# Patch columns copied by ScalarE into adjacent buffers, and patch matmuls over 128 rows

## The chip, the cores and the metric

The kernel runs on one core of a Trainium2 chip. The metric is device microseconds of one launch. Before the change it is 2998.12 us, the median of 3 runs (2997.93 to 2998.35).

## What is computed

64 images of 3x224x224 are cut into 8x8 patches of 3x28x28, and each patch becomes a token by a linear layer (2352 inputs to 128). Ahead of the 64 patch tokens stands a class token; behind them stand 77 text tokens, whose tree positional encoding is computed from 64x77 integers. So each image has a sequence of 142 tokens of width 128. One attention block with 16 heads (causal) and one mixture of 16 routed and 2 shared experts follow, each behind a layer norm and with a residual.

```
patches = X.reshape(B, C, 8, 28, 8, 28).transpose(0, 2, 4, 1, 3, 5).reshape(B, 64, 2352)
h = concat([cls, patches @ W.T + b]) * pos_embed      # then the text tokens behind
h = h + attn(layernorm(h));  h = h + ffn(layernorm(h))
```

## The kernel before, in words

Every engine has its own program; semaphores order them. The program runs in stages: a setup (weights are loaded, transposed and folded), the patch and tree stage, layer norm 1, attention, layer norm 2 with the gate, the shared experts with the dispatch, the routed experts, and the combination.

The change is in the patch and tree stage, with two lines of the setup. The stage has 8 turns. A turn handles two chunks (`u` = 0, 1) of 4 images. SyncE (`patch_sp`) loads a chunk into `x_tile[u]` with 12 DMAs: a partition is one (channel, row inside the patch), 84 in all, and along the partition lie 4 images x 8 patch rows x 224 pixels. The 28 pixels that one patch has in that row lie side by side, so the pixels at column offset `k` of all 256 patches lie 28 elements (112 bytes) apart. `x_tile` and the weights `patch_wT` are declared with 96 rows (`PE_ROWS`), of which rows 84 to 95 hold zeros; GpSimd writes them in `setup_pool` (L167 and L169, 32 partitions each).

TensorE (`patch_part`) takes a chunk with 28 float32 matmuls, one for each `k`, that add up in one PSUM bank: weights 96x128, moving operand 96x256 read with the step of 28 elements. Each float32 matmul is two MATMUL records in the profile. `patch_mm[u]` counts the finished chunks; it frees `x_tile[u]` for the next load and lets VectorE (`patch_out`) add bias and position into `hT`.

The tree encoding is interleaved: a turn has 56 patch matmuls in 7 parts of 8, and after each of the first six parts `tree_pe` does one level of the tree for two groups of 4 images (bf16 matmuls of 77 rows, L379 and L383). VectorE (L425, L426) and ScalarE (L444, one copy for each group) take the results of a level out of PSUM, and the matmuls of the next level wait for both (`tree_ev`, `tree_pw`). At the end of the turn there is a transpose (L390). The order on TensorE is thus written out by hand: part, level, part, level.

After the stage, `fill_pool` fills a part of `region` with zeros (it lies where `x_tile[0]` was), and SyncE (`weights_sp`) writes it to DRAM and loads the expert weights.

Of the kernel before, what the change touches and what calls it, by code (L numbers as in the profile page):

```python
# [19 lines left out]
IMAGES, CHANNELS, SIDE = 64, 3, 224  # L20
GRID, PATCH = 8, 28
D = 128
PATCHES = GRID * GRID
# [1 line left out]
SEQ = 1 + PATCHES + TEXT  # L25
TOKENS = IMAGES * SEQ
ROWS = CHANNELS * PATCH
PE_ROWS = 96
END_TOKEN = 2
HEADS, HD = 16, 32  # L30
QUADS, QH = 4, 4
# [20 lines left out]
TREE_LEVELS = 6  # L52


def build(nc, x, x_txt, tok_W, tok_b, tok_cls, tok_pos, txt_p, Wl, bl, Wq, Wk, Wv, Wo, bo,
          gate_w, re_w1, re_b1, re_w2, re_b2, se_w1, se_b1, se_w2, se_b2, out):
    ctx = ExitStack()
    with ctx:
        def sb(name, shape, dt=F32):
            return ctx.enter_context(nc.sbuf_tensor(name, shape, dt))  # L60

        def sem(name):
            return ctx.enter_context(nc.semaphore(name))

        bank = [ctx.enter_context(nc.psum_tensor(f"bank{i}", [128, 512], F32)) for i in range(8)]
# [5 lines left out]
        W_ELEMS = ALL_EXPERTS * EW  # L71
        patch_wT = xT[0:PE_ROWS, 5000:5000 + PATCH * D].rearrange("r (k d) -> r k d", k=PATCH)
        region = sb("region", [128, W_ELEMS])
# [17 lines left out]

        CHUNK_IMAGES = 4
        XT = CHUNK_IMAGES * GRID * SIDE
        x_tile = [region[0:PE_ROWS, u * XT:(u + 1) * XT] for u in range(2)]
        o = 2 * XT
        wl_sb = region[:, o:o + HEADS * D].rearrange("p (h i) -> p h i", h=HEADS)
        o += HEADS * D
# [9 lines left out]
        zero_rows = sem("zero_rows")  # L107
        setup_mm = sem("setup_mm")
        setup_ev = sem("setup_ev")
        fold_mm = sem("fold_mm")  # L110
# [4 lines left out]
        def settle(eng):  # L115

            eng.sem_inc(passed, 1)
# [36 lines left out]
        def setup_pool(pool):  # L154

            nc.gpsimd.memset(ident[:, :], 0.0).then_inc(pool_const, 1)
            pool.wait_ge(pool_const, 1)
            nc.gpsimd.affine_select(out=ident[:, :], in_=ident[:, :], compare_op=ALU.not_equal, fill=1.0,
                                    base=0, pattern=[[-1, 128]], channel_multiplier=1).then_inc(pool_const, 1)
            nc.gpsimd.memset(mean_of[:, :], 1.0 / D).then_inc(pool_const, 1)  # L160
            nc.gpsimd.memset(eps_col[:, :], LN_EPS).then_inc(pool_const, 1)
            pool.wait_ge(pool_const, 4)
            nc.gpsimd.tensor_copy(identb[:, :], ident[:, :]).then_inc(pool_const, 1)
            nc.gpsimd.tensor_tensor(centre[:, :], ident[:, :], mean_of[:, :], ALU.subtract).then_inc(pool_const, 1)

            pool.wait_ge(pool_const, POOL_CONST)
            nc.gpsimd.memset(xT[64:PE_ROWS, 5000:5000 + PATCH * D], 0.0).then_inc(zero_rows, 1)  # L167
            pool.wait_ge(zero_rows, 1)
            nc.gpsimd.memset(region[64:PE_ROWS, 0:2 * XT], 0.0).then_inc(zero_rows, 1)  # L169
            pool.wait_ge(zero_rows, 2)  # L170
        POOL_CONST = 6


# [99 lines left out]
        wk = [0]  # L273

        def carve(n, parts=128):
            a = work[0:parts, wk[0]:wk[0] + n]
            wk[0] += n
            return a
# [15 lines left out]
        SW = TEXT + 128 + 1  # L294
        seq_t = [carve(HALF * SW // 2, TEXT).bitcast(BF16).rearrange("p (b c) -> p b c", c=SW) for _ in range(2)]
        par_t = [carve(HALF * 78 // 2, TEXT).bitcast(BF16).rearrange("p (b c) -> p b c", c=78) for _ in range(2)]
        tree_bc = xT[0:TEXT, 0:IMAGES * TEXT].bitcast(BF16).rearrange("p (k b t) -> p k b t", k=2, t=TEXT)
        tree_dram = nc.dram_tensor("tree_dram", (2, IMAGES, TEXT), BF16, kind="Internal").ap()

# [137 lines left out]
                                            posc[:, 1:2], None, ALU.mult).then_inc(tree_h[u], 1)  # L437

        def tree_act(act):
            with act.Fori(0, IMAGES // (2 * HALF)) as i:  # L440
                for lv in range(TREE_LEVELS - 1):
                    for u in range(2):
                        act.wait_ge(tree_mm[u], i * 7 + lv + 1)
                        nc.scalar.copy(par_t[u][:, :, 0:TEXT],  # L444
                                       bank[2 * u + 1][0:TEXT, 0:HALF * TEXT].rearrange("p (b t) -> p b t", b=HALF)).then_inc(tree_pw[u], 1)


        CHUNKS = IMAGES // CHUNK_IMAGES
        assert CHUNKS // 2 == TURNS_1
        CP = CHUNK_IMAGES * PATCHES  # L450
        x_in = [sem(f"x_in{u}") for u in range(2)]
        patch_mm = [sem(f"patch_mm{u}") for u in range(2)]
        patch_ev = [sem(f"patch_ev{u}") for u in range(2)]
        x_v = x.rearrange("b c (g r) w -> b c r g w", r=PATCH)

        def patch_sp(sp):
            def load(u, b0):
                for b in range(CHUNK_IMAGES):
                    for c in range(CHANNELS):
                        sp.dma_start(x_tile[u][c * PATCH:(c + 1) * PATCH, b * GRID * SIDE:(b + 1) * GRID * SIDE],  # L460
                                     x_v[bass.ds(b0 + b, 1), c, :, :, :]).then_inc(x_in[u], 16)
            sp.wait_ge(zero_rows, 2)
            for u in range(2):
                load(u, u * CHUNK_IMAGES)
            with sp.Fori(1, CHUNKS // 2) as i:
                for u in range(2):
                    sp.wait_ge(patch_mm[u], i)
                    load(u, i * (2 * CHUNK_IMAGES) + u * CHUNK_IMAGES)

        PARTS = TREE_LEVELS + 1  # L470
# [2 lines left out]
        def patch_part(pe, i, part):  # L473
            for n in range(part * PART, (part + 1) * PART):
                u, k = divmod(n, PATCH)
                if k == 0:
                    pe.wait_ge(x_in[u], (i + 1) * (16 * CHANNELS * CHUNK_IMAGES))
                    pe.wait_ge(patch_ev[u], i + 1)
                    settle(pe)
                xv = x_tile[u].rearrange("r (n k) -> r k n", k=PATCH)  # L480
                ins = nc.tensor.matmul(bank[4 + u][:, 0:CP], patch_wT[:, k, :], xv[:, k, :],  # L481
                                       start=(k == 0), stop=(k == PATCH - 1))
                if k == PATCH - 1:
                    ins.then_inc(patch_mm[u], 1)

        def patch_dve(dve):

            dve.sem_inc(patch_ev[0], 1)
            dve.sem_inc(patch_ev[1], 1)
            nc.vector.tensor_copy(hT_img[:, :, 0:1].rearrange("p b s -> p (b s)"),  # L490
                                  posc[:, 0:1].to_broadcast([D, IMAGES])).then_inc(cls_done, 1)

        def patch_out(dve, i, u):
            dve.wait_ge(patch_mm[u], i + 1)
            nc.vector.scalar_tensor_tensor(
                hT_img[:, bass.ds(i * (2 * CHUNK_IMAGES) + u * CHUNK_IMAGES, CHUNK_IMAGES), 1:1 + PATCHES],
                bank[4 + u][:, 0:CP].rearrange("p (b t) -> p b t", b=CHUNK_IMAGES), patch_b[:, :],
                posT[:, 1:1 + PATCHES].unsqueeze(1).to_broadcast([D, CHUNK_IMAGES, PATCHES]),
                ALU.add, ALU.mult).then_inc(patch_ev[u], 1)
# [8 lines left out]

        def fill_pool(pool):

            for u in range(2):
                pool.wait_ge(patch_mm[u], CHUNKS // 2)
            nc.gpsimd.memset(fill, 0.0).then_inc(fill_ready, 1)
            pool.wait_ge(fill_ready, 1)
            nc.gpsimd.iota(fill.bitcast(I32)[:, :, D], pattern=[[1, FT]], base=ASSIGNED,
                           channel_multiplier=FT).then_inc(fill_ready, 1)

        def fill_sp(sp):
            sp.wait_ge(fill_ready, 2)
            rows = slot_rows[0:SLOTS, :].rearrange("(f p j) c -> f p j c", p=128, j=FT)  # L520
            for f in range(FILLS):
                sp.dma_start(rows[f, :, :, :], fill).then_inc(fill_out, 16)
            sp.wait_ge(fill_out, 16 * FILLS)
# [459 lines left out]
            return w[:, HIDDEN + k * 128:HIDDEN + (k + 1) * 128]  # L983

        def weights_sp(sp):
            for u in range(2):
                sp.wait_ge(patch_mm[u], CHUNKS // 2)
            sp.wait_ge(fold_mm, QUADS + 3)
            fill_sp(sp)
            for e in range(ALL_EXPERTS):  # L990
                if e == LATE:
                    sp.wait_ge(o_mm, IMAGES + 1)
                got = early_w if e < LATE else late_w
                w1, w2 = (se_w1[e, :, :], se_w2[e, :, :]) if e < SHARED else (re_w1[e - SHARED, :, :], re_w2[e - SHARED, :, :])
                sp.dma_start(expert_w[:, e, 0:HIDDEN], w1).then_inc(got, 16)
                sp.dma_start(expert_w[:, e, HIDDEN:2 * HIDDEN].rearrange("p (k h) -> p k h", k=FB),
                             w2.rearrange("(k p) h -> p k h", p=128)).then_inc(got, 16)
# [503 lines left out]
        @block.sync  # L1501
        def _(sp):
            setup_loads(sp)
            tree_sp(sp)
            patch_sp(sp)
            weights_sp(sp)
            routed_sp(sp)
            final_sp(sp)
# [81 lines left out]
```

## Time and profile before

| | |
|---|---|
| median of 3 runs | 2998.12 us |
| the profiled execution's own time | 2995.95 us |
| its span, first to last instruction | 2993.9 us |
| busy over the span: TensorE, VectorE, ScalarE, GpSimd | 89%, 56%, 41%, 33% |
| mean granted clock of TensorE | 0.851 of full speed |
| patch and tree stage on TensorE | from 54.6 us to about 533.5 us |
| line of the patch matmul (L481) in the chain that ended last | 14% of the span |

The span lacks some 2 us of the execution's own time. TensorE's clock has two levels, 1.2 and 2.4 GHz; 0.5 and 1.0 in the profile's column PEclk are these two, and a value between them is a stretch that had both. PE is TensorE's matmuls, PEld its weight loads, DVE VectorE, ACT ScalarE, POOL GpSimd, SP SyncE, SPq SyncE's queue of DMA issues.

### The profile page before, as it was taken

What the parts mean: (1) busy time and instruction counts of PE and PEld (TensorE: products, weight loads), DVE (VectorE), ACT (ScalarE), POOL (GpSimd) and SP (SyncE); (2) the same over time, 40 slices, a digit from 0 to 9 for tenths busy, and PEclk for the clock granted to TensorE, in tenths of its full rate; (3) what the DMA queues carried; (4) which work ended last, traced back from release to release, by engine and by line L of the source; (5) the groups of instructions that cost most, each with busy time, mean ns of one, the idle gap of its engine ahead of it and who ended that gap; (6) DMA issues with size and microseconds to landing.
All of it is one profiled execution on the core that took longest, in us unless ns stands there. A gap on an engine that the chain in (4) does not pass through costs nothing.

```text
span 2993.9 us, 68034 instructions
## 1 busy us (share of the span) xinstructions
PE 2671.3 (89%) x21259; PEld 2145.9 (72%) x21389; DVE 1671.7 (56%) x4475; ACT 1239.9 (41%) x4592; POOL 980.0 (33%) x1272
## 2 busy tenths in 40 slices
PE   4999999779999999999999983578777999999999
PEld 3666666457777777777777752466667999999976
DVE  4111111677777777777777778522225555555557
ACT  0010000445555555555555551344444555555520
POOL 3000000223223222232222320477775555555510
PEclk6555555689999999999999975799998999999965
DMA  6343432810000000000000010011112222222245
GB/s 131 76 85 77 84 76 53 317 43 0 0 0 0 0 0 0 0 0 0 0 0 0 0 35 1 27 53 52 52 51 59 68 67 66 68 67 67 67 155 178
DMA packets 149409, 155.31 MB, mean 52 GB/s; under 512 B 25456, under 2 KB 125612, under 8 KB 147052
## 3 DMA queue, kind: packets, MB, share of 16 engines
q1 hardware_dynamic: 130310, 116.26, 14.9%
q0 software_dynamic: 19072, 38.72, 4.0%
q8 instruction: 13, 0.21, 0.0%
q14 instruction: 14, 0.11, 0.0%
HBM read 91.47 MB, written 63.43 MB: 52 GB/s over the span
## 4 chain that ended last, share of the span: by engine, by line
PE 72%; DVE 9%; issue 8%; POOL 7%; DMA 2%; ACT 1%; SPq 0%; DVEq 0%; POOLq 0%; ACTq 0%
PE bank L481 14%; PE bank L1323 10%; PE bank L1342 9%; PE bank L669 7%; POOL slot_rows L1270 7%; PE bank L657 5%; PE bank L706 4%; PE bank L663 4%; PE bank L698 3%; PE bank L785 3%; DVE work L587 2%; PE bank L717 2%; PE bank L1438 2%; PE bank L1436 1%; DMA slot_rows<-work 1%
## 5 line engine op out<-in xcount | busy, mean ns | idle before, releaser
L821 ACT ACTIVATE work<-bank,work 128x128 f32<-128x128 f32 x1028 | 363.5, 367 | 295.1 <-DVE work L880 295.1
L1352 ACT ACTIVATE xT<-bank,xT 128x128 f32<-128x128 f32 x1200 | 342.4, 369 | 265.8 <-PE bank L1323 265.7
L481 PE MATMUL bank<-region,xT 96*128 96x256 f32 x896 | 436.2, 656 | 14.7 <-DMA region<-in_x_dram 14.7
L1399 POOL DMA_INDIRECT routed_rows<-xT x300 | 323.2, 1077 | 275.5 <-DVE xT L1386 192.7
L795 POOL TENSOR_SCALAR region<-work,head_rows 128x512 f32<-128x512 f32 x260 | 178.9, 688 | 660.9 <-DVE work L872 660.9
L481 PEld LDWEIGHTS bank<-region,xT 96*128 96x128 f32 x896 | 274.6, 314 | 135.2 <-issue 127.7
L1363 DVE COPY xT<-region 128x1028 f32 x302 | 212.1, 702 | 244.2 <-issue 146.9
L1270 POOL DMA_INDIRECT slot_rows<-work x288 | 276.4, 960 | 183.9 <-DVE work L1255 107.6
L1323 PE MATMUL bank<-xT 128*128 128x128 f32 x2408 | 335.3, 282 | 0.0
L1342 PE MATMUL bank<-xT 128*128 128x128 f32 x2400 | 316.9, 274 | 0.0
L1323 PEld LDWEIGHTS bank<-xT 128*128 128x128 f32 x2408 | 292.8, 192 | 15.0 <-DVE xT L1369 3.5
L1342 PEld LDWEIGHTS bank<-xT 128*128 128x128 f32 x2400 | 292.1, 192 | 0.0
L669 PE MATMUL bank<-work,region 128*128 128x128 f32 x2064 | 272.0, 275 | 9.2 <-POOL region L796 2.5
L669 PEld LDWEIGHTS bank<-work,region 128*128 128x128 f32 x2064 | 271.0, 192 | 9.6
L444 ACT CAST work<-bank 77x308 bf16<-77x308 f32 x80 | 33.1, 414 | 473.4 <-PE bank L383 470.4
L923 DVE COPY work<-bank 128x512 f32<-128x512 f32 x256 | 173.7, 679 | 72.5 <-PE bank L706 72.5
L821 ACT ACTIVATION_READ_ACCUMULATOR work<-bank,work 128x1 f32 x1028 | 210.9, 205 | 0.0
L425 DVE CAST work<-bank 77x308 bf16<-77x308 f32 x80 | 38.2, 477 | 300.7 <-PE bank L383 300.7
L1253 DVE COPY work<-bank 128x512 f32<-128x512 f32 x72 | 49.8, 692 | 275.9 <-DMA slot_rows<-work 273.3
L880 DVE TENSOR_REDUCE work<-bank 128x4 f32<-128x512 f32 x258 | 176.1, 683 | 29.5 <-PE bank L669 29.5
L706 PEld LDWEIGHTS bank<-ident,work 128*128 128x128 f32 x1024 | 116.6, 141 | 101.0 <-DVE work L890 67.3
L890 DVE TENSOR_TENSOR work<-work 128x512 f32<-128x512 f32 x257 | 177.9, 692 | 8.8
(235 smaller groups left out, 4559.9 us busy)
## 6 DMA issues: line engine op xcount, KB each, us to landing
region<-in_x_dram SPq DMA_DIRECT2D x192, 196.0 KB
slot_rows<-region SPq DMA_DIRECT2D x16, 1225.5 KB, 19.8
xT<-slot_rows SPq DMA_DIRECT2D x302, 64.5 KB, 1.8
xT<-routed_rows SPq DMA_DIRECT2D x17, 1024.0 KB, 5.6
region<-in_L_ffn_re_w_dram SPq DMA_DIRECT2D x32, 256.0 KB, 5.7
routed_rows<-xT POOLq DMA_INDIRECT x300, 2.7
slot_rows<-work POOLq DMA_INDIRECT x288, 2.3
out_dram<-xT SPq DMA_DIRECT2D x17, 256.0 KB, 2.4
```

The costliest lines, as they stand in the source:

```text
L481: ins = nc.tensor.matmul(bank[4 + u][:, 0:CP], patch_wT[:, k, :], xv[:, k, :], start=(k == 0), stop=(k == PATCH - 1))
L669: last = nc.tensor.matmul(bank[g % 2][:, h * MAIN:(h + 1) * MAIN], qz[u][:, g, h, 0:MAIN], qk[u][:, QUADS + g, 0:MAIN], start=False, stop= ...
L706: last = nc.tensor.transpose(bank[2 + g % 2][:, h * MAIN:(h + 1) * MAIN], probs[g % 2][:, h * MAIN:(h + 1) * MAIN], ident[:, :])
L795: nc.gpsimd.tensor_scalar(qz[u][:, :, h, :], qk[u][:, 0:QUADS, 0:MAIN], head_rows[:, h:h + 1], 0.0, ALU.mult, ALU.add).then_inc(qz_ready, 1)
L821: nc.scalar.activation(probs[g % 2][:, h * MAIN:(h + 1) * MAIN], bank[g % 2][:, h * MAIN:(h + 1) * MAIN], ACT.Exp, bias=nmax[u][:, n:n + 1 ...
L890: nc.vector.tensor_tensor(p, p, r.unsqueeze(2).to_broadcast([128, QH, MAIN]), ALU.mult).then_inc(norm_done, 1)
L1270: nc.gpsimd.indirect_dma_start(slot_rows, bass.IndirectOffsetOnAxis(ap=send_to[a][:, k:k + 1], axis=0), send[a][:, k, :], None).then_inc(s ...
L1323: last = nc.tensor.matmul(bank[2 + c % 2][:, k * 128:(k + 1) * 128], w1_blocks(tile_w[c % 3], k), slot_xT[c % 2], start=True, stop=True)
L1342: last = nc.tensor.matmul(bank[4 + u % 2][:, 0:D], act_r[u % 2][:, k, :], w2_blocks(tile_w[u % 3], k), start=(k == 0), stop=(k == FB - 1))
L1352: nc.scalar.activation(act_r[u % 2][:, k, :], bank[2 + u % 2][:, k * 128:(k + 1) * 128], ACT.Gelu, bias=tile_w[u % 3][:, 2 * HIDDEN + k:2 ...
L1363: nc.vector.tensor_copy(tile_w[c % 3].unsqueeze(1), expert_w[:, bass.ds(e, 1), :]).then_inc(w_ready, 1)
L1399: nc.gpsimd.indirect_dma_start(routed_rows, bass.IndirectOffsetOnAxis(ap=y_to[u], axis=0), y_row[u], None).then_inc(y_sent[u], 16)
```

## The change

ScalarE now copies the pixels before TensorE reads them. A copy takes 7 of the 28 column offsets of a chunk (`KG` = 7, a group) from `x_tile[u]` and writes them to `x_cols[g]`, `[k, n]`, so that the 256 columns of one patch matmul lie side by side. A copy has 84 rows of 7 x 256 = 1792 elements; its read steps 28 elements. There are 4 groups in a chunk, 8 in a turn, and 4 buffers `x_cols`, two in `region` behind the x tiles, where the attention weights lay, and two in `work`. They have 128 rows, as `patch_wT` has now; GpSimd zeroes rows 64 to 127 of the buffers once, after the weights' folding has ended (`fold_mm`), and the zeroing of the x tiles goes. The patch matmul reads 128 rows with adjacent columns.

In a turn ScalarE copies groups 0 and 1, then after the two tree copies of levels 0 to 4 the groups 2 to 6, and then group 7. A copy waits until TensorE has finished the group four before it (`cols_mm`), and a chunk's first copy for the chunk's load. TensorE waits for the copy of a group (`cols_ev`) at its first matmul. A load of the next chunk now waits for the chunk's four copies, and no longer for its 28 matmuls. SyncE's first loads no longer wait for the zeros.

```diff
-PE_ROWS = 96
+PE_ROWS = 128
...
-        x_tile = [region[0:PE_ROWS, u * XT:(u + 1) * XT] for u in range(2)]
+        x_tile = [region[0:ROWS, u * XT:(u + 1) * XT] for u in range(2)]
+        KG = 7
+        GROUPS = PATCH // KG
+        GX = KG * CHUNK_IMAGES * PATCHES
...
-            pool.wait_ge(zero_rows, 1)
-            nc.gpsimd.memset(region[64:PE_ROWS, 0:2 * XT], 0.0).then_inc(zero_rows, 1)
-            pool.wait_ge(zero_rows, 2)
+            pool.wait_ge(fold_mm, QUADS + 3)
+            for g in range(GROUPS):
+                nc.gpsimd.memset(x_cols[g][64:PE_ROWS, :, :], 0.0).then_inc(zero_rows, 1)
+            pool.wait_ge(zero_rows, 1 + GROUPS)
...
         def tree_act(act):
+            act.wait_ge(zero_rows, 1 + GROUPS)
             with act.Fori(0, IMAGES // (2 * HALF)) as i:
+                def columns(n):
+                    u, g = divmod(n, GROUPS)
+                    if g == 0:
+                        act.wait_ge(x_in[u], (i + 1) * (16 * CHANNELS * CHUNK_IMAGES))
+                    act.wait_ge(cols_mm, i * (2 * GROUPS) + (n + 1))
+                    settle(act)
+                    nc.scalar.copy(x_cols[g][0:ROWS, :, :],
+                                   x_tile[u].rearrange("r (n k) -> r k n", k=PATCH)[:, g * KG:(g + 1) * KG, :]).then_inc(cols_ev, 1)
+                for n in range(2):
+                    columns(n)
                 for lv in range(TREE_LEVELS - 1):
                     for u in range(2):
                         act.wait_ge(tree_mm[u], i * 7 + lv + 1)
                         nc.scalar.copy(par_t[u][:, :, 0:TEXT],
...
+                    columns(lv + 2)
+                columns(TREE_LEVELS + 1)
...
-            sp.wait_ge(zero_rows, 2)
...
-                    sp.wait_ge(patch_mm[u], i)
+                    sp.wait_ge(cols_ev, i * (2 * GROUPS) - (1 - u) * GROUPS)
...
                 if k == 0:
-                    pe.wait_ge(x_in[u], (i + 1) * (16 * CHANNELS * CHUNK_IMAGES))
                     pe.wait_ge(patch_ev[u], i + 1)
+                if k % KG == 0:
+                    pe.wait_ge(cols_ev, i * (2 * GROUPS) + (n // KG + 1))
                     settle(pe)
-                xv = x_tile[u].rearrange("r (n k) -> r k n", k=PATCH)
-                ins = nc.tensor.matmul(bank[4 + u][:, 0:CP], patch_wT[:, k, :], xv[:, k, :],
+                ins = nc.tensor.matmul(bank[4 + u][:, 0:CP], patch_wT[:, k, :], x_cols[k // KG][:, k % KG, :],
                                        start=(k == 0), stop=(k == PATCH - 1))
-                if k == PATCH - 1:
-                    ins.then_inc(patch_mm[u], 1)
+                if k % KG == KG - 1:
+                    ins.then_inc(cols_mm, 1)
...
-            dve.wait_ge(patch_mm[u], i + 1)
+            dve.wait_ge(cols_mm, i * (2 * GROUPS) + (u + 2) * GROUPS)
...
-            for u in range(2):
-                pool.wait_ge(patch_mm[u], CHUNKS // 2)
+            pool.wait_ge(cols_ev, CHUNKS * GROUPS)
...
-            for u in range(2):
-                sp.wait_ge(patch_mm[u], CHUNKS // 2)
+            sp.wait_ge(cols_mm, (CHUNKS + 1) * GROUPS)
```

## Rows read from the trace of the kernel before

**Rows 1.** The page, part 2: granted clock in 40 slices, in tenths

```profile
PEclk6555555689999999999999975799998999999965
```

**Rows 2.** The chain of waits, 0 to 560 us: start, us, what

```profile
54.59 7.78 PE bank L481 x16
...
174.50 7.59 PE bank L481 x16
...
234.37 7.59 PE bank L481 x16
```

**Rows 3.** Windows of one turn: engines' busy us, clock, DMA share, GB/s

```profile
174.50:234.37 59.87, 59.87 (x210) 41.58 (x210) 10.07 (x33) 5.42 (x11) 0.00 (x0) 0.50 0.39 80
```

**Rows 4.** Timeline of one tree level and part: start, us, what, idle before

```profile
122.81 0.95 ACT L444 CAST work<-bank 77x308 bf16<-77x308 f32 x2 [22.65 <-PE bank L383]
...
123.11 7.78 PE L481 MATMUL bank<-region,xT 96*128 96x256 f32 x16
...
130.71 0.45 PE L379 MATMUL bank<-work 77*77 77x81 bf16 x4
...
131.77 7.79 PE L481 MATMUL bank<-region,xT 96*128 96x256 f32 x16
```

**Rows 5.** Timeline of PE in the shared experts, 1955 to 1969 us

```profile
1958.44 0.48 PE L1224 MATMUL bank<-ident,work 128*128 128x128 f32 x1 [3.02 <-DVE work L1255]
1958.71 5.10 PE L1228 MATMUL bank<-work,region 128*128 128x256 f32 x16
1963.65 3.62 PE L1234 MATMUL bank<-work,region 128*128 128x256 f32 x16
1967.10 0.27 PE L1224 MATMUL bank<-ident,work 128*128 128x128 f32 x1
1968.23 0.33 PE L1224 MATMUL bank<-ident,work 128*128 128x128 f32 x1 [0.86 <-DVE work L1255]
```

**Rows 6.** Windows in the shared experts and at the end

```profile
1958.80:1961.80 3.00, 3.00 (x9) 2.37 (x9) 0.00 (x0) 1.91 (x3) 2.39 (x3) 0.52 0.20 66
...
1963.70:1967.00 3.30, 3.30 (x17) 2.91 (x16) 0.00 (x0) 0.92 (x3) 2.62 (x3) 1.00 0.18 60
2880.00:2900.00 20.00, 20.00 (x64) 13.55 (x64) 13.90 (x50) 1.72 (x3) 0.00 (x0) 0.50 0.63 203
```

**Rows 7.** Timeline of PE at the end, 2876 to 2884 us

```profile
2878.12 0.79 PE L1438 MATMUL bank<-b_rows,xT 18*128 18x128 f32 x2
```

**Rows 8.** Groups of ACT by form: shapes, count | busy us, mean ns

```profile
L1184 ACT ACTIVATE work<-work 128x1136 f32<-128x1136 f32 x1 | 1.1, 1149 | 13.3 <-DVE work L1106 13.3
...
L1186 ACT ACTIVATE work<-work 128x284 f32<-128x284 f32 x1 | 0.4, 439 | 19.9 <-DVE work L1119 19.9
```

**Rows 9.** Groups of DVE by form, 1810 to 1905 us

```profile
L1140 DVE COPY work<-bank 128x512 f32<-128x512 f32 x2 | 2.1, 1068 | 2.3 <-PE bank L1065 2.2
L1162 DVE TENSOR_TENSOR work<-bank,work 128x512 f32<-128x512 f32 x2 | 2.1, 1057 | 0.1
...
L1102 DVE COPY work<-bank 128x512 f32<-128x512 f32 x2 | 1.4, 688 | 0.7 <-PE bank L1051 0.7
...
L1140 DVE COPY work<-bank 128x112 f32<-128x112 f32 x1 | 0.4, 358 | 0.0
```

**Rows 10.** Timeline of all engines, 0 to 100 us

```profile
5.70 12.04 POOL L169 MEMSET region<- 32x14336 f32 x1
5.88 11.88 DVE L231 TENSOR_SCALAR poly_row<-poly_row 1x7 f32<-1x7 f32 x1
...
16.74 0.28 SPq L152 DMA_DIRECT2D b_rows<-in_L_ffn_se_b_dram  x1
...
25.42 0.67 SPq L350 DMA_DIRECT2D tree_dram<-work  x1
...
29.11 62.23 SPq L460 DMA_DIRECT2D region<-in_x_dram  x36
```

**Rows 11.** Windows around the third load

```profile
91.00:95.00 4.00, 4.00 (x10) 2.71 (x9) 0.00 (x0) 0.00 (x0) 0.00 (x0) 0.50 0.99 187
```

More of the change, by code:

```diff
@@ L296, in build @@
         par_t = [carve(HALF * 78 // 2, TEXT).bitcast(BF16).rearrange("p (b c) -> p b c", c=78) for _ in range(2)]
+        x_cols = [a.rearrange("r (k n) -> r k n", k=KG) for a in
+                  (region[:, 2 * XT:2 * XT + GX], region[:, 2 * XT + GX:2 * XT + 2 * GX], carve(GX), carve(GX))]
+        assert wk[0] <= 9600 and 2 * XT + 2 * GX <= W_ELEMS
         tree_bc = xT[0:TEXT, 0:IMAGES * TEXT].bitcast(BF16).rearrange("p (k b t) -> p k b t", k=2, t=TEXT)
@@ L445, in tree_act @@
                                        bank[2 * u + 1][0:TEXT, 0:HALF * TEXT].rearrange("p (b t) -> p b t", b=HALF)).then_inc(tree_pw[u], 1)
+                    columns(lv + 2)
+                columns(TREE_LEVELS + 1)
+        assert TREE_LEVELS + 2 == 2 * GROUPS
+        cols_mm, cols_ev = sem("cols_mm"), sem("cols_ev")
         CHUNKS = IMAGES // CHUNK_IMAGES
@@ L451, in build @@
         x_in = [sem(f"x_in{u}") for u in range(2)]
-        patch_mm = [sem(f"patch_mm{u}") for u in range(2)]
         patch_ev = [sem(f"patch_ev{u}") for u in range(2)]
@@ L476, in patch_part @@
                 if k == 0:
-                    pe.wait_ge(x_in[u], (i + 1) * (16 * CHANNELS * CHUNK_IMAGES))
                     pe.wait_ge(patch_ev[u], i + 1)
+                if k % KG == 0:
+                    pe.wait_ge(cols_ev, i * (2 * GROUPS) + (n // KG + 1))
                     settle(pe)
-                xv = x_tile[u].rearrange("r (n k) -> r k n", k=PATCH)
-                ins = nc.tensor.matmul(bank[4 + u][:, 0:CP], patch_wT[:, k, :], xv[:, k, :],
+                ins = nc.tensor.matmul(bank[4 + u][:, 0:CP], patch_wT[:, k, :], x_cols[k // KG][:, k % KG, :],
                                        start=(k == 0), stop=(k == PATCH - 1))
-                if k == PATCH - 1:
-                    ins.then_inc(patch_mm[u], 1)
+                if k % KG == KG - 1:
+                    ins.then_inc(cols_mm, 1)
         def patch_dve(dve):
+            dve.sem_inc(cols_mm, GROUPS)
             dve.sem_inc(patch_ev[0], 1)
```

## The prediction

> **What bounds the kernel now.** I first read the page's clock line: slices 1 to 7 of 40 stand at 5 or 6 tenths, so the patch and tree stage runs at TensorE's lower level, 1.2 GHz, while most later slices show 9 [rows 1]. The chain of waits comes next: from 54.59 us on it is patch matmuls (L481), and the same place of two successive turns stands at 174.50 and 234.37, so a turn takes 59.87 us and the 8 turns 479 us, to 533.6 [rows 2]. The windows of that turn show why: TensorE busy all 59.87 us, at 0.50, VectorE 10 us, ScalarE 5.4 us, DMA at 0.39 [rows 3]. TensorE is the bound and nothing hides it. Last, the timeline inside a turn: 8 patch matmuls (16 passes) from 123.11 to 130.71, 7.60 us or some 0.467 us a pass, then 1.06 us for a tree level until 131.77 [rows 4]. Seven parts make 53.2 us; levels and the transpose are the other 6.7.
>
> **What a pass can cost.** Rows with the shape after the change (128 rows, 256 adjacent columns, float32) lie in the shared experts: L1234's 16 passes run from 1963.65 to 1967.10, 3.45 us, at clock 1.00, so 0.216 a pass; the 16 before them (L1228), from 1958.71, start at 0.52 and take 4.94 [rows 5, 6]. At 1.2 GHz I estimate twice 0.216, 0.431. So the patch pass now is 0.036 longer than the low clock alone asks for.
>
> Does the clock rise? L481 keeps TensorE busy without a gap for 479 us and stays at 0.50. So does the end of the kernel, where adjacent columns are read but half of the passes have 18 rows, busy 20.00 of 20 us at 0.50 [rows 3, 6, 7]. The full-row passes of L1228 came after 3.02 us of idle, at 0.52, and the next stretch is at 1.00; after the later gap of 0.86 us TensorE went on [rows 5, 6]. What parts the two kinds in this trace is rows and column step, and the change alters both. I take the upper level as likely, not sure. The Trainium skill (TensorE: Matmul & The Clock Gate, section on what is actually happening) has the gate follow how busy the engine has been lately, with no word on rows; by that page alone L481 should already run fast, and the trace disagrees.
>
> **The change part by part.**
>
> *Patch passes.* A part falls from 7.60 to 3.45 + 0.15 (what it has now above 16 passes) = 3.6 us; seven parts 25.2. At the low clock a part would be 6.9 to 7.6. The rest of a turn, 6.7, lies between 3.3 (all of it halves) and 6.7; I take 4.0, since the full-row passes halve.
>
> *ScalarE's copies*, 8 a turn, 64 in all, of 1792 elements. Contiguous, SBUF to SBUF, the engine takes 0.833 us per 1000 elements above 0.20 (1149 against 439 ns for 1136 and 284): 1.70 us [rows 8]. No ACT row reads float32 with a wide step. The nearest are VectorE's: L1140 writes and L1162 reads with steps of 71 elements; 512 elements take 1068 and 1057 ns where the plain copy L1102 takes 688 [rows 9]. By the ratio, 1.55, a copy costs 2.63; by the slope of L1140 ((1068 - 358)/400 = 1.775 ns an element) 0.2 + 3.18 = 3.38. The present patch pass, also stepped, needs 1.82 ns a column, much the same. I take 3.1; the ends are 1.70 and 3.7 (2.06 ns an element, 1057/512, on all of it).
>
> The Trainium skill has it both ways. Its page SBUF — State Buffer (section on the DMA port swizzle, note on cachelines) makes each access to a new 16-byte line pay, which agrees with L1140's 1068 ns against 688. Its page ScalarE: Activation LUTs (section What ACT_TABLE_LOAD costs) has one element per cycle for every function, 186 ns + 0.833 ns an element, which agrees with rows 8 and is the rival of full-rate copies below.
>
> *Where the copies lie.* The eight need 25 us, and ScalarE's tree copies and table load 5.4 more [rows 3], within the turn, but not beside TensorE at will. The copy for group lv + 2 stands behind the two tree copies of level lv in ScalarE's order, and these end 0.65 us after the next part has begun (122.81 + 0.95 against 123.11) [rows 4]. With 0.1 for two semaphores the group is ready 3.85 us into the part, and TensorE wants it after 6 - lv matmuls of 0.431: 2.59, 2.16, 1.72, 1.29, 0.86. The waits are 1.26, 1.69, 2.13, 2.56, 2.99, together 10.6 us. At the turn's boundary group 7, the table load and groups 0 and 1 follow one another (3.1 + 1.3 + 3.1 + 3.1) against about 10 us of TensorE's work: 1.0 more. Queued behind each copy are only the next level's tree copies, which TensorE reaches later.
>
> *Clock after these waits.* A gap of 3.02 us cost the next 16 passes 4.94 - 3.45 = 1.5 us, one of 0.86 nothing [rows 5]. I charge it for the three gaps over 2 us: 4.5. Turn: 25.2 + 4.0 + 10.6 + 1.0 + 4.5 = 45.3. Eight turns: 8 x (59.87 - 45.3) = 116.6 us saved.
>
> *Loads.* A turn brings 24 x 196 KB = 4.8 MB, which at 187 GB/s is 25.8 us [rows 11]. A chunk's load now leaves when its four copies have ended, and has over 20 us until it is wanted; hidden at a turn of 45 and of 33.
>
> *Setup.* GpSimd's clearing of the x tiles (L169) runs from 5.70 to 17.74, and VectorE's L231, 7 elements, from 5.88 to 17.76: it is stopped until the other ends [rows 10]. Without it the text chain is some 11 us earlier, but SyncE still issues setup loads until 17.02. So the tree table's store moves from 25.42 to 17.0 and the image loads, 3.69 behind it, from 29.11 to 20.7: 8.4 us earlier, and the first chunk too. TensorE then waits for the first copy, 3.2. The new clearing, 4 x 1792 elements of at most 0.84 ns (12.04 us for 14336), 6 us, comes after the folding and well before the chunk; it may stop VectorE as long, in time when it would wait for the loads. Net gain 5.2, between 0 and 8.4.
>
> *The end.* GpSimd's fill is released by the last copy, earlier than by the last matmul, and its DRAM writes stay behind it: nothing. What follows works on the same data.
>
> **Sum.** 2995.95 - 116.6 - 5.2 = 2874 by the profiled execution's own time (span 2993.9 and some 2 us around it); the median of the runs is 2.2 above it: 2876.
>
> **Rivals.**
> - *Full-rate copies.* At 1.70 a group is ready 2.45 us into a part; waits 0, 0.29, 0.73, 1.16, 1.59 = 3.8, none long enough to be charged. Turn 25.2 + 4.0 + 3.8 = 33.0, saved 215, start 6.6: 2776. For it: the only ACT rows; against it: VectorE at every wide step.
> - *The clock stays down, the step goes.* Passes of 0.431: parts 7 x 6.98 = 48.9, rest 6.7, waits 0, 0.4, 1.3, 2.1 at the last levels = 3.9. Turn 59.5, saved 3, start 5.2: 2990. For it: the tree's 77 rows and the idle waits stay in the turn; against it: rows 6.
> - *Slower: TensorE gains nothing and must wait for ScalarE.* If the 0.467 were neither rows nor step (zeros add no work), parts stay 53.2 and rest 6.7, and the copies come 3.85 us into a part against 0.95 a matmul: waits 0.05, 1.0, 1.95 = 3.0. Turn 62.9, 24 lost, start 5.2 back: 3017. It turns slower once the waits pass 0.65 us a turn. With the clock up, the copies would make it slower only from about 5.6 us each (turn 60).
> - *The edit does less than it says*, a load or the zeros ordering the stage anew: within 0.2% of before.
>
> **How the numbers follow.** Likeliest case 0.54, its own range 2835 (no clock loss, turn 40.8) to 2930 (turn 52, clock low half the time); full-rate copies 0.24; clock down with adjacent columns 0.08, of which some falls within 0.2%; slower 0.09; nothing 0.05. The range goes from 2768, just past the full-rate copies, to 2985, near the third case; what is left out is under 0.2. A difference of 0.2%, 6 us, is about what a measurement of this kernel can tell from none. Faster 0.84, same 0.07, slower 0.09.
>
> **What would show it.** Patch passes 0.216 apart within a part and PEclk near 1.0 (0.5 if the clock rival holds); ACT copies of 84x1792 near 3.1 us, or 1.7; TensorE's waits for ScalarE growing from level 0 to 4; first patch matmul near 49 us; no 12 us instruction on VectorE in the setup. I would be wrong by most if the patch stage still stood at 0.50.

## The result, and the profile after

The changed kernel takes 2867.74 us (median of 4 runs, 2865.71 to 2870.22), the one before 2998.02 beside it: ratio 0.957, 95% interval 0.955 to 0.959. 2876 was forecast, within 2768 to 2985. The profiled execution took 2868.45 us (span 2866.7), 127.5 less than the one before. TensorE is busy 85% of the span instead of 89%, ScalarE 51% instead of 41%.

From the page after, the clock line and the patch matmul's dearest group (its line is now L502; columns: line, engine, names, shapes, count, busy us, mean ns, idle before and its releaser):

```profile
PEclk7999996999999999999999865999989999999965
...
L502 PE MATMUL bank<-region,xT 128*128 128x256 f32 x448 | 124.2, 428 | 67.0 <-ACT region L456 67.0
```

Slices 2 to 6 stand at 9 where they stood at 5 [rows 1], and the group, where nothing came before it but one wait for a load, now waits for ScalarE.

The chain of waits gives the turn: the copy behind the first tree level, in the first and in the last of the eight turns (start, us, what).

```profile
58.09 3.49 ACT work L456
...
368.60 3.49 ACT work L456
```

(368.60 - 58.09)/7 = 44.4 us a turn, against 59.87 [rows 2]. Around one turn, the timeline of TensorE (start, us, what, idle before and its releaser):

```profile
132.69 5.46 PE L502 MATMUL bank<-work,xT 128*128 128x256 f32 x12 [3.00 <-ACT work L456]
...
138.40 3.71 PE L502 MATMUL bank<-work,xT 128*128 128x256 f32 x16
141.95 0.45 PE L397 MATMUL bank<-identb,work 77*128 77x77 bf16 x8
...
146.37 2.83 PE L502 MATMUL bank<-region,xT 128*128 128x256 f32 x12
150.52 1.10 PE L502 MATMUL bank<-work,xT 128*128 128x256 f32 x4 [1.32 <-ACT work L456]
...
152.07 2.40 PE L502 MATMUL bank<-work,xT 128*128 128x256 f32 x10
156.22 1.54 PE L502 MATMUL bank<-work,xT 128*128 128x256 f32 x6 [1.74 <-ACT work L456]
...
158.20 1.97 PE L502 MATMUL bank<-work,xT 128*128 128x256 f32 x8
162.32 3.58 PE L502 MATMUL bank<-region,xT 128*128 128x256 f32 x8 [2.15 <-ACT region L456]
165.74 0.33 PE L386 MATMUL bank<-work 77*77 77x93 bf16 x4
...
166.38 1.53 PE L502 MATMUL bank<-region,xT 128*128 128x256 f32 x6
170.50 2.40 PE L502 MATMUL bank<-region,xT 128*128 128x256 f32 x10 [2.58 <-ACT region L456]
...
173.43 1.10 PE L502 MATMUL bank<-region,xT 128*128 128x256 f32 x4
177.52 2.84 PE L502 MATMUL bank<-work,xT 128*128 128x256 f32 x12 [2.99 <-ACT work L456]
...
184.05 0.45 PE L397 MATMUL bank<-identb,work 77*128 77x77 bf16 x8
185.73 3.26 PE L502 MATMUL bank<-region,xT 128*128 128x256 f32 x14 [1.24 <-ACT region L456]
189.16 0.67 PE L502 MATMUL bank<-region,xT 128*128 128x256 f32 x2 [0.17 <-ACT region L456]
```

A part without a wait takes 3.55 us (138.40 to 141.95) where it took 7.60 [rows 4]. Each part behind one of the first five tree levels stops once, from level to level earlier in the part (after 12, 10, 8, 6 and 4 of its 16 passes) and for longer. The same place on ScalarE:

```profile
146.27 0.73 ACT L463 CAST work<-bank 77x308 bf16<-77x308 f32 x2 [2.11 <-PE bank L390]
146.89 3.49 ACT L456 COPY work<-region 84x1792 f32<-84x1792 f32 x1
```

The copy cannot start before the two tree copies, and ends at 150.38; TensorE goes on at 150.52. Of ScalarE's groups over the stage, all 64 copies:

```profile
L456 ACT COPY region<-region 84x1792 f32<-84x1792 f32 x32 | 110.7, 3484 | 0.1
L456 ACT COPY work<-region 84x1792 f32<-84x1792 f32 x32 | 110.4, 3475 | 0.0
```

3.48 us each, not 3.1. A window behind the third of the waits (columns as in rows 3):

```profile
162.00:166.00 4.00, 3.68 (x15) 2.97 (x16) 0.00 (x0) 0.18 (x1) 0.00 (x0) 0.57 0.99 201
```

After the wait of 2.15 us eight passes took 3.42 us (162.32 to 165.74) at clock 0.57. After the longer ones of 2.58 and 2.99 us in the same turn the passes went at full pace (12 in 2.84 us from 177.52), while after the last wait of the turn before, of 3.00 us, 12 took 5.46 (132.69). In the eight turns there are 24 waits over 2 us; slow passes, some 0.43 us each instead of 0.216, stand behind 11 of them. The setup, in the timeline of all engines:

```profile
5.88 0.22 DVE L235 TENSOR_SCALAR poly_row<-poly_row 1x7 f32<-1x7 f32 x1
...
16.99 0.66 SPq L357 DMA_DIRECT2D tree_dram<-work  x1
...
19.71 28.25 SPq L482 DMA_DIRECT2D region<-in_x_dram  x24
...
45.71 1.28 ACT L456 ACT_TABLE_LOAD   x1 [45.71 <-DMA region<-in_x_dram]
...
50.58 6.55 PE L502 MATMUL bank<-region,xT 128*128 128x256 f32 x16 [23.52 <-ACT region L456]
```

VectorE's instruction of 11.88 us now takes 0.22, the loads start 9.4 us earlier [rows 10], and TensorE starts 4.0 us earlier than at 54.59 [rows 2].

### The profile page after: what moved, and what is told of

The parts are those of the page before. It is cut to its first block, busy times and chain, and to the rows that moved or that the text cites. A ratio compares the mean times of both kernels' runs of the same rounds, so it can differ in the third digit from the quotient of the medians.

```text
span 2866.7 us, 68356 instructions
## 1 busy us (share of the span) xinstructions
PE 2443.5 (85%) x21259; PEld 2014.9 (70%) x21389; DVE 1658.0 (58%) x4475; ACT 1453.7 (51%) x4656; POOL 977.7 (34%) x1275
## 4 chain that ended last, share of the span: by engine, by line
PE 63%; issue 10%; DVE 9%; ACT 8%; POOL 8%; DMA 2%; SPq 1%; DVEq 0%; POOLq 0%; ACTq 0%
PE bank L1343 10%; PE bank L1362 9%; PE bank L690 8%; POOL slot_rows L1290 7%; PE bank L678 5%; PE bank L502 4%; PE bank L727 4%; PE bank L684 4%; ACT region L456 3%; ACT work L456 3%; PE bank L719 3%; PE bank L806 3%; DVE work L608 2%; PE bank L738 2%; PE bank L1458 2%
## 5 line engine op out<-in xcount | busy, mean ns | idle before, releaser
L837 ACT COPY work<-bank 128x512 f32<-128x512 f32 (+1 forms) x130 | 74.4, 572 | 245.9 <-PE bank L684 245.9
L502 PE MATMUL bank<-region,xT 128*128 128x256 f32 x448 | 124.2, 428 | 67.0 <-ACT region L456 67.0
L678 PE MATMUL bank<-work,qkv_w 128*128 128x142 f32 x1040 | 162.1, 299 | 8.4 <-POOL work L812 8.4
L1234 ACT ACTIVATE work<-bank,b1T 128x256 f32<-128x256 f32 x288 | 117.9, 477 | 93.0 <-PE bank L1248 92.1
```

The costliest lines, as they stand in the source:

```text
L678: last = nc.tensor.matmul(b[:, (k - 3 * j) * SEQ:(k - 3 * j + 1) * SEQ], qkv_w[:, c, QH * g:QH * g + QH, :], xs[u], start=True, stop=True)
```

## Experiments

What was open: whether the rows, the step or both had made the passes slow; whether ScalarE's waits cost what was forecast, and through the copy's place or its length; and what moved the start. In the first three kernels no copy is made: they are the kernel before with one or both edits to the matmul.

### e1: 128 rows, the step kept

```diff
-PE_ROWS = 96
+PE_ROWS = 128
```

> The kernel before with 128 declared rows instead of 96 in weights and pixels, the step of 28 elements kept, no copies. Theory A (rows alone hold the clock down): clock near 1.0 from 60 to 500 us; the passes then either halve (0.233 us, a time near 2790) or stay near 0.467 because the stepped read sets their pace (near 2998). Theory B (the column step holds it down): clock 0.50, passes 0.467, 2998. Theory C (both must change): as B here.

2969.98 us in one run, beside 2995.28 before. A window, and TensorE's timeline of one part:

```profile
100.00:200.00 100.00, 100.00 (x371) 48.03 (x370) 17.06 (x56) 7.16 (x17) 0.00 (x0) 1.00 0.38 78
```

```profile
127.38 7.68 PE L481 MATMUL bank<-region,xT 128*128 128x256 f32 x16
134.88 0.34 PE L379 MATMUL bank<-work 77*77 77x85 bf16 x4
...
135.51 7.71 PE L481 MATMUL bank<-region,xT 128*128 128x256 f32 x16
```

The clock stands at 1.00, so rows alone raise it. Yet the 16 passes take 7.50 us, 0.469 each, where they took 7.60 at 0.50 [rows 4], 0.475 by the same measure: the stepped pass is hardly sped up by the clock. What the clock gave lies in the tree levels: from 134.88 to the next part at 135.51 is 0.63 us, against 1.06. It is the second branch of theory A, with 25 us that its number left out. Weights and pixels got their rows together, so which of the two counts is not shown.

### e2: adjacent columns, 96 rows

```diff
-                xv = x_tile[u].rearrange("r (n k) -> r k n", k=PATCH)
+                xv = x_tile[u].rearrange("r (k n) -> r k n", k=PATCH)
```

> The kernel before with 96 rows, but the patch matmul reads 256 adjacent columns of the chunk (other pixels than the patch's, so the output of the patch stage is another), no copies. Theory A (rows): clock 0.50, passes 0.431, a turn of some 56 us, 2966. Theory B (step): clock 1.0, passes 0.216, a turn near 29 us, 2750. Theory C (both must change): as A here.

2752.65 us in one run.

```profile
100.00:200.00 100.00, 98.79 (x715) 86.19 (x714) 32.68 (x107) 17.68 (x38) 0.00 (x0) 1.00 0.83 166
```

```profile
123.39 3.69 PE L481 MATMUL bank<-region,xT 96*128 96x256 f32 x16
126.92 0.32 PE L379 MATMUL bank<-work 77*77 77x85 bf16 x4
```

Adjacent columns raise the clock too, with 96 rows, and here the passes halve: 3.53 us for 16. Theory B's numbers hold for this kernel, though e1 shows that B is not all: either edit lifts the clock where TensorE hardly waits, but only the step is paid in passes.

### e3: both, without copies

Both edits of e1 and e2.

> Both edits of the matmul together, without any copy by ScalarE (again other pixels than the patch's): all three theories expect clock 1.0, passes of 0.216 us, a turn near 29 us and a time near 2750; the difference to the changed kernel, some 15 us a turn, is then what the waits for the copies cost. A clock that is still 0.50 would say that none of the three holds.

2755.98 us in one run, clock 0.98 in the same window:

```profile
100.00:200.00 100.00, 96.40 (x692) 84.30 (x691) 31.80 (x106) 16.80 (x39) 0.00 (x0) 0.98 0.78 157
```

The rows add nothing here. The changed kernel is 112 us slower, although its loads start earlier: that is what its waits for the copies, and the slow passes behind some of them, cost.

### e4: the copies one group earlier

```diff
-                for n in range(2):
+                for n in range(3):
                     columns(n)
...
-                    columns(lv + 2)
-                columns(TREE_LEVELS + 1)
+                    columns(lv + 3)
```

> The changed kernel with the copies one group earlier in ScalarE's order (groups 0 to 2 at the head of the turn, group lv + 3 behind the tree copies of level lv). Theory: the waits of 1.3 to 3.0 us behind each level come from the place of the copy, so they go, and ScalarE's own work, 8 x 3.48 + 4.1 + 1.3 = 33.3 us a turn, becomes the bound: turn 33.5 to 35, time 2780 to 2795. Rival (the loads or the buffers hold TensorE as well, or the order is not the cause): the turn stays near 44, 2868.

2766.21 us (4 runs), ratio to before 0.923 (0.922 to 0.925); some 101 us faster than the changed kernel.

```profile
100.00:200.00 100.00, 94.26 (x658) 77.53 (x659) 30.44 (x100) 99.91 (x63) 0.00 (x0) 1.00 0.73 154
```

```profile
139.57 1.28 ACT L456 ACT_TABLE_LOAD   x1
...
171.35 1.28 ACT L456 ACT_TABLE_LOAD   x1
```

The waits behind the levels are gone (what is left is at the turn's boundary), the clock stays at 1.00, and ScalarE is busy 99.91 of 100 us: it is the bound. A turn is 31.78 us; 33.5 at least was expected, because ScalarE's instructions were added up end to end, where the rows show two tree copies in 0.7 to 0.8 us and neighbours overlapping by 0.1 to 0.2 (146.27 and 146.89 in the result). The place of the copies, with the slow passes behind the waits that it made, cost 12.6 us a turn.

### e5: copies of adjacent elements

```diff
-                                   x_tile[u].rearrange("r (n k) -> r k n", k=PATCH)[:, g * KG:(g + 1) * KG, :]).then_inc(cols_ev, 1)
+                                   x_tile[u].rearrange("r (k n) -> r k n", k=PATCH)[:, g * KG:(g + 1) * KG, :]).then_inc(cols_ev, 1)
```

> The changed kernel, but each copy reads 1792 adjacent elements (other pixels than the patch's); order, rows and waits stay. Theory (the step sets the pace of a copy, as it sets that of a pass): a copy takes 0.2 + 1792 x 0.833 ns = 1.70 us instead of 3.48, TensorE's waits fall from 12.2 to some 4 us a turn, turn 34 to 36, time 2785 to 2800. Rival (84 rows or ScalarE's write set it): copies stay at 3.48 and the time at 2868.

2770.58 us in one run. One of ScalarE's two groups of copies (the other has 1684 ns), and TensorE's timeline at the waits that are left:

```profile
L456 ACT COPY work<-region 84x1792 f32<-84x1792 f32 x28 | 46.6, 1688 | 0.0
```

```profile
130.65 1.97 PE L502 MATMUL bank<-region,xT 128*128 128x256 f32 x8 [0.37 <-ACT region L456]
...
135.43 2.40 PE L502 MATMUL bank<-region,xT 128*128 128x256 f32 x10 [0.81 <-ACT region L456]
...
140.70 2.84 PE L502 MATMUL bank<-work,xT 128*128 128x256 f32 x12 [1.24 <-ACT work L456]
```

1.69 us, so the step doubles a copy. The time lies below what was expected, since the expectation kept two losses of the changed kernel that are gone here: these short waits cost no clock, which stood at 1.00 from 60 to 280 us, and at the turn's boundary TensorE no longer waits. A turn is 31.8 us. The figure of the Trainium skill (ScalarE: Activation LUTs, section What ACT_TABLE_LOAD costs), 186 ns and 0.833 ns an element, agrees here with 1.69 us for 1792 elements, and not for the stepped 3.48; there its page SBUF — State Buffer (section on the DMA port swizzle, note on cachelines), by which each new line is paid, has the right sign.

### e6: the early clearing put back

```diff
+            nc.gpsimd.memset(region[64:96, 0:2 * XT], 0.0).then_inc(zero_x, 1)
+            pool.wait_ge(zero_x, 1)
             pool.wait_ge(fold_mm, QUADS + 3)
...
+            sp.wait_ge(zero_x, 1)
             for u in range(2):
                 load(u, u * CHUNK_IMAGES)
```

> The changed kernel with GpSimd's early clearing of 32 rows of the x tiles put back, and SyncE's first load waiting for it as before. Theory: VectorE's seven-element instruction again lasts near 12 us, the first image load is issued near 29 instead of 19.7 us, the first patch matmul starts near 59.7 instead of 50.6, and the time is 9 us longer, 2877. Rival (something else moved the loads): VectorE is not stopped and the loads still start near 20.

2874.33 us in one run, 6.6 above the changed kernel's median.

```profile
5.70 12.04 POOL L173 MEMSET region<- 32x14336 f32 x1
5.88 11.88 DVE L239 TENSOR_SCALAR poly_row<-poly_row 1x7 f32<-1x7 f32 x1
...
24.82 0.67 SPq L361 DMA_DIRECT2D tree_dram<-work  x1
...
28.52 4.46 SPq L486 DMA_DIRECT2D region<-in_x_dram  x5
```

```profile
59.10 3.32 PE L507 MATMUL bank<-region,xT 128*128 128x256 f32 x7 [19.99 <-ACT region L460]
```

The stop of VectorE is back with the clearing, and the first matmul 8.5 us later. SyncE's own wait for the zeros ends with the clearing, at 17.74; what holds the loads is the tree table's store ahead of them, at 24.82 where the changed kernel has 16.99. The start did move for the reason given. The stage's last part starts 6.3 us later (408.75 against 402.43), so some 2 us were regained within the stage.

### e7: the changed kernel with 96 rows

```diff
-PE_ROWS = 128
+PE_ROWS = 96
...
-                ins = nc.tensor.matmul(bank[4 + u][:, 0:CP], patch_wT[:, k, :], x_cols[k // KG][:, k % KG, :],
+                ins = nc.tensor.matmul(bank[4 + u][:, 0:CP], patch_wT[:, k, :], x_cols[k // KG][0:PE_ROWS, k % KG, :],
```

> The changed kernel with 96 rows in weights and column buffers instead of 128. Theory (adjacent columns alone let the clock rise): clock near 0.93 in the stage, turn 44.4, time 2868 within 0.2%. Rival (with the idle waits between the parts the 128 rows are needed to hold the clock): clock near 0.5 in the stage, turn up to 58, time up to 2980.

2904.68 us (4 runs, 2898.72 to 2912.55), ratio to before 0.969 (0.967 to 0.970). A window and one line of TensorE's timeline, then the same window of the changed kernel:

```profile
60.00:280.00 220.00, 188.11 (x905) 147.60 (x904) 41.69 (x136) 139.31 (x83) 0.00 (x0) 0.69 0.46 95
...
142.97 5.46 PE L502 MATMUL bank<-work,xT 96*128 96x256 f32 x12 [2.09 <-ACT work L456]
```

```profile
60.00:280.00 220.00, 161.89 (x1034) 130.78 (x1034) 48.60 (x160) 158.88 (x96) 0.00 (x0) 0.93 0.53 107
```

The theory missed: here the 128 rows are worth 37 us, and the clock is 0.69 where e2, with the same rows and hardly a wait, had 1.00. The rival has the sign, some half of its fall in clock and a third of its time. Behind a wait of 2.09 us 12 passes take 5.46 us, twice 2.84 (177.52 in the result). TensorE waits less than in the changed kernel (32 us of 220 instead of 58), so the loss is in slower passes and not in longer waits.

### e8: e4 with ScalarE's turns written out

```diff
-            with act.Fori(0, IMAGES // (2 * HALF)) as i:
+            for i in range(IMAGES // (2 * HALF)):
```

> The order of e4_ahead with ScalarE's eight turns written out instead of a loop, so that no activation table is loaded at the head of a turn. Theory (ScalarE is the bound of e4_ahead): the turn falls by the 1.28 us of the load from 31.8 to near 30.5, the time from 2766 to 2756. Rival (TensorE or the loads bound already): no change, 2766.

2757.55 us (4 runs), ratio to before 0.920 (0.919 to 0.922), 9 us under e4.

```profile
60.00:280.00 220.00, 215.75 (x1522) 179.29 (x1522) 70.24 (x232) 219.90 (x133) 0.00 (x0) 1.00 0.74 153
```

The table load at the head of each turn was on the path, as the theory of a bound ScalarE asks. TensorE is now nearly as full as ScalarE.

### e9: GpSimd takes two of the eight copies

On the order of e4, looped, GpSimd copies group 1 of each chunk with its own counter; ScalarE keeps six.

```diff
-                for n in range(3):
+                for n in (0, 2):
                     columns(n)
...
-                    columns(lv + 3)
+                    if lv < 4:
+                        columns((3, 4, 6, 7)[lv])
...
+        def columns_pool(pool):
+            with pool.Fori(0, IMAGES // (2 * HALF)) as i:
+                for u in range(2):
+                    n, g = u * GROUPS + 1, 1
+                    pool.wait_ge(x_in[u], (i + 1) * (16 * CHANNELS * CHUNK_IMAGES))
+                    pool.wait_ge(cols_mm, i * (2 * GROUPS) + (n + 1))
+                    settle(pool)
+                    nc.gpsimd.tensor_copy(x_cols[g][0:ROWS, :, :],
+                                          x_tile[u].rearrange("r (n k) -> r k n", k=PATCH)[:, g * KG:(g + 1) * KG, :]).then_inc(cols_pv, 1)
...
```

> The order of e4_ahead, looped as there, but GpSimd copies group 1 of each chunk, so ScalarE has six copies a turn. Theory (ScalarE bounds e4_ahead, TensorE's own work is next): ScalarE needs 6 x 3.5 + 4.1 + 1.3 = 26.4 us a turn, TensorE 29 to 30 bounds, turn near 29.7, time 2748 to 2757. Rival (GpSimd's copies stop VectorE, as its clearing stopped it in the setup, and the tree levels wait for VectorE): turn 33 or more, time above 2775.

2744.81 us (4 runs, 2743.74 to 2746.16), ratio to before 0.916 (0.914 to 0.918): the fastest of all, and 123 us under the changed kernel.

```profile
60.00:280.00 220.00, 220.00 (x1609) 192.81 (x1608) 73.76 (x243) 193.62 (x131) 55.19 (x17) 1.00 0.74 153
...
L476 POOL COPY region<-region 84x1792 f32<-84x1792 f32 x15 | 52.9, 3525 | 161.6 <-DMA region<-in_x_dram 93.1 <-PE bank L517 68.5
...
L432 DVE CAST work<-bank 77x308 bf16<-77x308 f32 x78 | 36.8, 472 | 105.7 <-PE bank L390 105.7
```

TensorE is busy 220.00 of 220 us at 1.00: the stage is bound by its matmuls again. A turn is 28.5 us, below the 29.7 of the theory, and so the time is below its range. GpSimd needs 3.53 us for a copy, and VectorE's casts are not stopped by it (472 ns; 477 in the kernel before).

### e10: e4 with 96 rows

The edit of e7 on e4.

> e4_ahead with 96 rows instead of 128. Theory (rows matter to the clock only together with idle waits, and e4_ahead has hardly any): clock near 1.0 in the stage, 2766 within 0.3%. Rival (96 rows lower the clock whenever copies feed TensorE, as in e7_copies96): clock near 0.7, 2790 to 2810.

2765.81 us (4 runs), ratio to before 0.923 (0.922 to 0.925), as e4.

```profile
60.00:280.00 220.00, 207.15 (x1453) 171.50 (x1452) 68.02 (x224) 219.69 (x131) 0.00 (x0) 1.00 0.73 151
```

Without the long waits 96 rows are as good as 128. So e7's loss needs both: fewer rows and a TensorE that waits for long.

## Why the prediction was right, and where it was not

The time was forecast to some 8 us, by a sum most of whose terms held, with one cause misread and two errors that cancelled.

*What makes a pass slow: the step that failed.* The prediction put 0.431 of the pass's 0.467 us down to the 1.2 GHz level and 0.036 to the rest, and so gave the halving to the clock. e1 shows the opposite: at 1.00 the stepped pass still takes 0.469; e2 takes the step away and gets 0.22 with 96 rows, at 1.00. The stepped read sets the pace at either level. The prediction had the number for it in hand, 1.82 ns a column beside VectorE's stepped 1.775 ns an element [rows 9], but used it for the copy alone. The total survived because the change removes the step and raises the clock at once: without the clock an adjacent pass takes about the forecast 0.431 (12 in 5.46 us after 132.69 and in e7), without the adjacent read the clock gives next to nothing (e1). The second rival (clock down, adjacent columns at 0.431) is what e7 shows in stretches; its waits add up to 3.8, not 3.9, which moves its time by 1 us. The slower rival rested on 0.467 coming from neither rows nor step, and e2 rules that out.

*The clock.* Rows and step were rightly named as what parts slow stretches from fast ones. The runs add that each alone lifts the clock while TensorE hardly waits (e1, e2), and that with adjacent columns and waits of over 2 us the rows count (e7 against the changed kernel). Why the rows and the step move the clock stays open. The Trainium skill (TensorE: Matmul & The Clock Gate, section on what is actually happening) has the gate follow how busy the engine has been recently; TensorE without a gap stands at 0.50 in the kernel before and at 1.00 in e1 with more rows alone, and how busy it was does not tell these two apart.

*The copy.* 3.48 us instead of 3.1, inside the ends of 1.70 and 3.7; the slope of L1140, 3.38, was the better of the two estimates. e5 shows the other end, 1.69.

*The waits.* The place and the growth from level to level were as forecast. The delay is best taken from starts, since the idle column begins after the modelled end of the last pass: 150.52 - (146.37 + 12 x 0.216) = 1.56, and likewise 1.99, 2.40, 2.83 and 3.23, together 12.0 for 10.6. At four of the seven boundaries between turns TensorE waited some 1.8 (once before the first pass and once before group 1, at 185.73 and 189.16); at the other three, where slow passes had gone before, it did not wait (142.23 follows the transposes of 141.95 at once). On the average that is the 1.0 forecast. e4 shows that the place was the cause.

*The clock after the waits: the term that was mis-sized.* 4.5 us a turn was charged, 1.5 for each of three waits over 2 us. Seven parts of 3.55, levels and transpose of 3.8 (5 x 0.61 to 0.70 and twice 0.3), waits of 12.0 and a boundary of 1.0 make 41.7; what remains of 44.4 is some 2.7. Slow passes stood behind 11 of the 24 such waits, at 1.1 to 2.6 us each: behind the third wait of a turn in seven turns, behind the fourth in one, behind the fifth, the longest, in three. So the length of a wait, by which the term was charged, does not decide alone, and what does is not shown. The term was 1.8 too large and the waits 1.4 too small, for copies that were too short: that the two nearly cancel is luck.

*The start.* 4.0 us for 5.2: the first chunk came 8.9 us earlier (45.71), but in front of the first copy stands a table load of 1.28 us that the sum had only at the turns' boundary.

*Sum.* 8 x (59.87 - 44.4) + 4.0 = 127.8 of the 127.5 us between the two profiled executions. Next to nothing is left for the stages behind.

Rows 84 to 127 hold zeros in every kernel with 128 rows; whether other contents would act otherwise was not tried.

## What to carry to other kernels

Where a matmul's moving operand is read with a wide step, compare its pitch with that of an adjacent read in the same trace before blaming the clock: a higher clock did next to nothing for the stepped one. A rearranging copy costs its own stepped read on another engine, and its place in that engine's order counted here as much as its length (e4, 101 us; e5, 97 us); issue it one buffer earlier than the consumer needs, and split it once the copying engine is full. Rows added to a matmul paid here with stepped reads and no wait (e1, 25 us) and with adjacent reads and long waits (e7, 37 us); with adjacent reads and hardly a wait they changed nothing (e2 and e3, e4 and e10).

## What the runs showed of the hardware

- The same stepped float32 read of 1792 elements takes 3.48 us on ScalarE and 3.53 on GpSimd, some 1.95 ns an element, and 1.82 ns a column in a TensorE pass, at 0.50 and at 1.00 alike: three engines at nearly one pace.
- GpSimd's clearing stops a VectorE instruction of seven elements for 11.88 us, while its copies of 3.53 us left VectorE's casts out of PSUM as they were (472 ns).
- A loop of ScalarE pays a table load of 1.28 us at each turn's head, though it only copies (e4); written out, it pays one at the start (e8).
